# Causal mask of the transposed scores: from a selection on GpSimd to one 512-column matmul on TensorE

## The chip, the cores and the metric

The kernel runs on one core of one Trainium2 chip. The core has five engines that run side by side, each through its own instructions in order: TensorE (PE, with PEld for its weight loads), VectorE (DVE), ScalarE (ACT), GpSimd (POOL) and SyncE (SP), which here only issues transfers. They wait for one another through semaphores. TensorE writes to PSUM, which has eight banks of 128 x 512 float32; the other buffers lie in SBUF. The metric is the device time of the program in microseconds (us), lower is better.

## The reference

Eight blocks b of 128 tokens of width 128 go through two layers. Only the first attention is touched by the change:

```python
qh = (q @ W_q.T).reshape(b, s, H, DK).transpose(0, 2, 1, 3)   # H = 16 heads of DK = 8
kh = (k @ W_k.T).reshape(b, s, H, DK).transpose(0, 2, 1, 3)
vh = (v @ W_v.T).reshape(b, s, H, DK).transpose(0, 2, 1, 3)
scores = jnp.einsum('bhqd,bhkd->bhqk', qh, kh)
causal = jnp.triu(jnp.ones((s, s), bool), k=1)
scores = jnp.where(causal, -jnp.inf, scores)
attn = jax.nn.softmax(scores / np.sqrt(DK).astype(np.float32), axis=-1)
ctx = jnp.einsum('bhqk,bhkd->bhqd', attn, vh)
...
return ctx @ W_o.T + b_o
```

After it come, for each block, a feed-forward layer with ternary weights and rounded activations, an attention with one head, and then, over all blocks, a mixture of 8 experts with a residual multilayer perceptron. A layer norm stands ahead of each.

## The kernel before

**The first attention.** The 16 heads of a block are worked on in 4 units u of 4 heads (`HU`). The queries and keys are split into high, middle and low bfloat16 parts, written to DRAM and read back so that the parts of one head stand on 48 neighbouring partitions: heads of even units on partitions 0 to 47, of odd units on 64 to 111 (`unit_cols`: side = u % 2, first partition 64 * side). For each unit:

- `scores{u}` (L1012, L1015): one bfloat16 matmul of 128 x 512 columns writes a causal mask (0 or -1e30) into the bank, with the identity as its weights, and four matmuls of 128 columns add the scores, queries on partitions. They serve only for the row maxima: `max{u}` on DVE (L737).
- `max_h`, `max_m` on POOL (L387, L391) split the negated maxima in two bfloat16 parts, `turn_max` on PE (L1024) transposes them, `copy_nm` on ACT (L515) copies them to `nm_t`, and `put_m` on SP (L250) puts them as two more rows next to the queries (rows 48 and 49 of each side) by two transfers.
- `scores_t{u}` (L1037): four matmuls of 50 rows x 128 columns give the scores less the maximum, transposed: keys on partitions, queries along the 512 columns.
- `exp{u}` on ACT (L524) writes the exponentials into one of four buffers `pr`; `mask{u}` on POOL (L398) sets those with key > query to zero in place, by an affine selection over 128 x 512 float32; `values{u}` on PE (L1055, L1060) multiplies by the values and by ones, eight recorded matmuls each (float32 takes two passes).
- `recip_c`, `div_c` (L747, L754) divide, `out_proj` (L1069) projects, `x1` (L760) adds.

**The rest of a block.** Feed-forward: statistics, `rstd_f`, `shift_f` on POOL (L409, L413, L421), `norm_f` (L535), `amax_f`, `step_f`, `round_f`, `turn_fq` (L1082), `gate` (L1089), `up` (L1095), `up_t` (L798), `turn_ft` (L1102), `down` (L1112). Then the second attention (`turn_ax` L1120, `att_scores` L1125 and L1126, `turn_p` L1132, `att_values` L1139), `turn_z`, `logits`.

**What sets the order.** All engines run orders that are written out by hand (`PE_ORDER`, `ACT_ORDER`, `DVE_ORDER`, `POOL_ORDER`, `SP_ORDER`), in which the steps of several blocks are interleaved; `name:b` is a step of block b, and `@k` in PE's the bank that it writes. SP issues writes and reads of queries and keys, the `put_m` of blocks 0 to 3, then the large loads, `load_iw` (2 MB) right ahead of `put_m:4` and `load_res`, `load_ow` (2 MB) behind it. After the blocks POOL scatters the tokens to the experts' slots (L444), and the experts run (L1209, L643, L1220), then come the gathers (L465) and the last sums.

Of the kernel before, what the change touches and what calls it, by code (L numbers as in the profile page):

```python
# [8 lines left out]
BF16 = mybir.dt.bfloat16  # L9
# [9 lines left out]
HU = 4  # L19
# [21 lines left out]
def gated_flamingo(nc, a):  # L41
    ctx = ExitStack()
    with ctx:
        def sb(name, shape, dt=F32):
            return ctx.enter_context(nc.sbuf_tensor(name, shape, dt))
# [4 lines left out]
        def dram(name, shape, dt):  # L50
# [28 lines left out]
        before_b = sb("before_b", [P, P], BF16)  # L79
        mask_b = sb("mask_b", [P, HU, P], BF16)  # L80
        half_neg = sb("half_neg", [P, 2])
        ranks = sb("ranks", [P, E])
# [90 lines left out]
            s_ready max_done nm_split nmt_ready nm_copied m_in0 m_in1  # L173
            st_ready exp_done masked pv_done c_div wo_ready x1_done
            f_var f_rstd f_norm f_inv f_scl round_ready fqt_ready fqt_copied gate_ready up_ready
# [134 lines left out]
        def _(g):  # L310
# [31 lines left out]
            def make_mask(b):  # L342
# [7 lines left out]
                                channel_multiplier=1).then_inc(s["mask_made"], 1)  # L350

            def zero_v(i):
                at = SLOT - DK + 2 * H * SLOT * i
                g.memset(v_st[:, (at if i else 0):at + 2 * H * SLOT], 0.0).then_inc(
                    s["vst_zero"], 1)
# [33 lines left out]
            def max_m(b):  # L389
                needs(("max_h", b))  # L390
                g.tensor_tensor(nm_p[:, b % 2, :, 1, :], nmax[:, b % 2], nm_p[:, b % 2, :, 0, :],  # L391
                                ALU.subtract).then_inc(s["nm_split"], 1)

            def mask_unit(u):
                def step(b):
                    n = NU * b + u
                    g.wait_ge(s["exp_done"], n + 1)
                    g.affine_select(out=pr[:, n % 4, :, :], in_=pr[:, n % 4, :, :],  # L398
                                    compare_op=ALU.is_ge, fill=0.0, base=0,
                                    pattern=[[0, HU], [1, P]],  # L400
                                    channel_multiplier=-1).then_inc(s["masked"], 1)
                return step

# [34 lines left out]
            def scatter(b):  # L438
                g.wait_ge(s["idx_ready"], GROUP_OF[b] + 1)
                if b == 0:  # L440
# [7 lines left out]

            steps_of = {"pow0": pow0, "make_mask": make_mask, "zero_v": zero_v,
                        "make_one": make_one, "make_zeros": make_zeros,  # L450
# [6 lines left out]
                        "scatter": scatter}  # L457
            steps_of.update({f"mask{u}": mask_unit(u) for u in range(NU)})
            for name, b in POOL_ORDER:
# [501 lines left out]
        def _(pe):  # L961
            last_use = {}

            def take(k, reader, count):
                if k in last_use:
                    pe.wait_ge(s[last_use[k][0]], last_use[k][1])
                last_use[k] = (reader, count)
                return bank[k]
# [59 lines left out]
            def scores_t(u):  # L1028
                def step(b):
                    n = NU * b + u  # L1030
                    side, hp = unit_cols(u)
                    rows_ = slice(64 * side, 64 * side + ROWS + MROW)
                    if u == 0:
                        pe.wait_ge(s[f"m_in{b % 2}"], 32 * (b // 2 + 1))
                    o = take(BANK[f"scores_t{u}", b], "exp_done", n + 1)
                    for j in range(HU):
                        last = pe.matmul(o[:, P * j:P * j + P], k_st[rows_, b, hp + j, :],  # L1037
                                         q_st[rows_, b, hp + j, :], start=True, stop=True)
                    last.then_inc(s["st_ready"], 1)
                return step  # L1040


            def values(u):
                def step(b):
                    n = NU * b + u
                    if u == 0:
                        pe.wait_ge(s["v_copied"], b // 2 + 1)
                        if b == 0:
                            pe.wait_ge(s["onest_made"], 1)
                    o = (take(BANK["values0", b], "c_div", b + 1) if u == 0  # L1050
                         else bank[BANK["values0", b]])
                    pe.wait_ge(s["masked"], n + 1)
                    for j in range(HU):
# [178 lines left out]
def banks(text):  # L1232
# [96 lines left out]
    scale_bo:0 add_bo:0 add_bo:1 pow0:6 add_bo:2 pow0:7 add_bo:3 add_bo:4 add_bo:5 zero_v:2  # L1329
    zero_v:3 add_bo:6 add_bo:7 make_routing:0 make_zeros:0 max_h:0 max_m:0 max_h:1 max_m:1  # L1330
    mask0:0 mask1:0 mask2:0 mask3:0 mask0:1 mask1:1 max_h:2 max_m:2 mask2:1 mask3:1 rstd_f:0
    mask0:2 mask1:2 max_h:3 max_m:3 shift_f:0 mask2:2 rstd_f:1 mask3:2 shift_f:1 max_h:4 max_m:4
    scl_f:0 scl_f:1 mask0:3 mask1:3 mask2:3 mask3:3 rstd_f:2 shift_f:2 mask0:4 mask1:4 scl_d:0
    mask2:4 mask3:4 max_h:5 max_m:5 scl_d:1 rstd_f:3 shift_f:3 scl_f:2 max_h:6 max_m:6 mask0:5
    mask1:5 scl_f:3 rstd_f:4 shift_f:4 mask2:5 rstd_a:0 mask3:5 shift_a:0 rstd_a:1 shift_a:1
    mask0:6 mask1:6 max_h:7 max_m:7 scl_d:2 mask2:6 mask3:6 scl_d:3 scl_f:4 rstd_f:5 shift_f:5
    rstd_a:2 shift_a:2 scl_f:5 rstd_f:6 shift_f:6 rstd_a:3 mask0:7 mask1:7 mask2:7 mask3:7
    shift_a:3 scl_d:4 scl_d:5 scl_f:6 rstd_f:7 shift_f:7 rstd_a:4 shift_a:4 rstd_a:5 shift_a:5
    rstd_e:0 scl_f:7 shift_e:0 rstd_e:1 shift_e:1 scl_d:6 scl_d:7 rstd_e:2 shift_e:2 rstd_a:6
    shift_a:6 rstd_a:7 shift_a:7 rstd_e:3 shift_e:3 rstd_e:4 shift_e:4 rstd_e:5 shift_e:5  # L1340
    rstd_e:6 shift_e:6 rstd_e:7 scatter:0 shift_e:7 scatter:1 scatter:2 scatter:3 scatter:4
    scatter:5 scatter:6 scatter:7""")

# [45 lines left out]
```

## Time and profile before

| what | value |
|---|---|
| median of 3 runs | 186.98 us (185.52, 186.98, 187.20) |
| profiled execution: its own time | 186.54 us |
| its span from the first to the last instruction | 184.4 us |
| mean granted TensorE clock of the span | 0.79 of full speed |
| PE busy | 144.0 us (78%) |
| DVE, POOL, ACT busy | 115.0, 97.3, 88.7 us |

How to read it: the span is what the rows of the trace cover; 2.1 us of the execution's own time lie around it. Times in rows are microseconds from the start of the span. A matmul's recorded length holds its way through the array, so the pitch between two starts, and not the length, says what one costs when they follow each other. The clock is given in tenths or as a share: 1.00 is 2.4 GHz and 0.50 is 1.2 GHz.

### The profile page before, as it was taken

The page shows a single profiled execution, that of the slowest core. Times are in us where ns is not written, and L with a number is a line of the kernel's source. Part 1 is how long each engine was busy: PE and PEld are TensorE (multiplying, and loading weights), DVE is VectorE, ACT ScalarE, POOL GpSimd, SP SyncE. Part 2 cuts the span into 40 slices and gives each one's busy share as a digit, 9 for nine tenths or more (in the row PEclk, how much of TensorE's full clock was granted, in tenths as well). Part 3 has the DMA queues.
Part 4 walks back from the last instruction along what each step waited for, and adds up shares of the span by engine and source line. Part 5 has one row for each costly group of instructions (what it writes and reads, how often), then busy time and mean ns, then how long its engine had stood idle before and what let it go on. Part 6 is the DMA issues. An engine that isn't in the chain of part 4 may idle for free.

```text
span 184.4 us, 4004 instructions
## 1 busy us (share of the span) xinstructions
PE 144.0 (78%) x1302; PEld 99.3 (54%) x1302; DVE 115.0 (62%) x357; ACT 88.7 (48%) x228; POOL 97.3 (53%) x223
## 2 busy tenths in 40 slices
PE   1399597999895921999988796689956994999990
PEld 1387233566553501575566473476644333899890
DVE  2289767797980540889997998775452382523335
ACT  2145301363333410656677977867732667465200
POOL 8899930093564320427885857828768630054600
PEclk9999855559965795799969999755555597899997
DMA  5935655354545999900000000000001004001043
GB/s 175 277 96 139 160 146 125 92 125 134 124 95 148 238 426 419 413 36 2 5 2 4 3 2 4 0 0 0 0 2 47 29 13 115 0 20 39 15 128 114
DMA packets 21204, 18.03 MB, mean 98 GB/s; under 512 B 14684, under 2 KB 18168, under 8 KB 20928
## 3 DMA queue, kind: packets, MB, share of 16 engines
q1 hardware_dynamic: 20096, 16.36, 29.5%
q0 software_dynamic: 512, 0.76, 1.3%
q10 hardware_dynamic: 576, 0.66, 1.0%
q8 instruction: 11, 0.18, 0.4%
q14 instruction: 9, 0.07, 0.1%
HBM read 12.22 MB, written 5.78 MB: 98 GB/s over the span
## 4 chain that ended last, share of the span: by engine, by line
PE 26%; SPq 23%; POOL 15%; DMA 11%; issue 11%; DVE 7%; ACT 4%; POOLq 0%; DVEq 0%; ACTq 0%
SPq L228 11%; SPq L240 8%; DMA q_st<-nm_t 5%; PE bank L1102 3%; PE bank L1055 3%; SPq L250 3%; POOL disp_dram L444 3%; PE bank L1209 3%; PE bank L1220 3%; PE bank L1060 2%; POOL rs L413 2%; PE bank L1139 2%; DMA part<-disp_dram 2%; POOL k_st L333 2%; DMA moe<-moe_dram 2%
## 5 line engine op out<-in xcount | busy, mean ns | idle before, releaser
L398 POOL TENSOR_SCALAR_AFFINE_SELECT pr<-pr 128x512 f32<-128x512 f32 x32 | 20.7, 667 | 21.9 <-ACT pr L524 21.9
L524 ACT ACTIVATE pr<-bank 128x512 f32<-128x512 f32 x32 | 18.0, 596 | 23.3 <-PE bank L1037 21.6
L737 DVE TENSOR_REDUCE nmax<-bank 128x4 f32<-128x512 f32 x32 | 21.3, 686 | 5.6 <-PE bank L1015 5.5
L1037 PE MATMUL bank<-q_st,k_st 50*128 50x128 bf16 x128 | 10.4, 251 | 10.0 <-DMA q_st<-nm_t 9.8
L1055 PE MATMUL bank<-pr,v_st 128*32 128x128 f32 x256 | 16.5, 337 | 1.4 <-POOL pr L398 1.4
L465 POOL DMA_INDIRECT moe_dram<-zeros,tok_i x8 | 7.8, 972 | 16.9 <-DVE zeros L931 13.3
L1012 PE MATMUL bank<-mask_b,ident_b 128*128 128x512 bf16 x32 | 15.2, 476 | 1.7 <-DMA q_st<-q_dram 1.7
L413 POOL TENSOR_TENSOR rs<-ve,half_neg 128x1 f32<-128x1 f32 (+1 forms) x24 | 14.8, 619 | 2.0
L1060 PE MATMUL bank<-pr,one_st 128*32 128x128 f32 x256 | 15.8, 325 | 0.0
L1015 PE MATMUL bank<-k_st,q_st 48*128 48x128 bf16 x128 | 15.4, 254 | 0.0
L1015 PEld LDWEIGHTS bank<-k_st,q_st 48*128 48x128 bf16 x128 | 8.7, 108 | 10.5 <-issue 10.5
L1037 PEld LDWEIGHTS bank<-q_st,k_st 50*128 50x128 bf16 x128 | 6.7, 108 | 13.5 <-DMA q_st<-nm_t 10.6
L643 ACT ACTIVATE h_t<-bank,cols 128x128 f32<-128x128 f32 x32 | 9.0, 372 | 6.9 <-PE bank L1209 6.9
L409 POOL TENSOR_SCALAR ve<-mv 128x1 f32<-128x1 f32 x24 | 5.3, 223 | 12.6 <-DVE mv L772 11.3
L747 DVE RECIPROCAL den<-bank 128x128 f32<-128x128 f32 x8 | 7.6, 953 | 6.0 <-PE bank L1060 6.0
L798 DVE SCALAR_TENSOR_TENSOR ft<-bank,fa,ft 128x512 f32<-128x512 f32 x8 | 6.0, 751 | 8.0 <-issue 7.5
L1055 PEld LDWEIGHTS bank<-pr,v_st 128*32 128x32 f32 x256 | 7.5, 128 | 5.3 <-issue 3.8
L1170 PE MATMUL bank<-a_t,w_res 128*128 128x512 f32 x16 | 10.3, 801 | 0.0
L444 POOL DMA_INDIRECT disp_dram<-z_tok,put_i x8 | 8.1, 1011 | 4.0 <-issue 4.0
L1060 PEld LDWEIGHTS bank<-pr,one_st 128*32 128x32 f32 x256 | 9.8, 137 | 0.3
L1209 PE MATMUL bank<-xn_t,iw 128*128 128x128 f32 x64 | 9.3, 296 | 0.0
L1220 PE MATMUL bank<-ow,h_t 128*128 128x128 f32 x64 | 8.7, 278 | 0.7 <-ACT h_t L643 0.7
(174 smaller groups left out, 356.4 us busy)
## 6 DMA issues: line engine op xcount, KB each, us to landing
iw<-iw_in SPq DMA_DIRECT2D x1, 2048.0 KB, 14.2
ow<-ow_in SPq DMA_DIRECT2D x1, 2048.0 KB, 17.3
k_st<-k_dram SPq DMA_DIRECT2D x16, 96.0 KB, 2.2
q_st<-q_dram SPq DMA_DIRECT2D x16, 96.0 KB, 2.3
w_raw<-w_ffn_in SPq DMA_DIRECT2D x1, 768.0 KB, 7.2
k_dram<-part SPq DMA_DIRECT2D x8, 96.0 KB, 1.9
q_dram<-part SPq DMA_DIRECT2D x8, 96.0 KB, 2.0
rows<-rows_in SPq DMA_DIRECT2D x1, 576.0 KB, 6.8
```

Source lines behind the costliest of these rows:

```text
L228: sp.dma_start(dr[b, p:p + count].rearrange("r p t -> p r t"), src).then_inc(s[f"{out_sem}{b % 2}"], 16)
L240: sp.dma_start(st_[64 * side:64 * side + ROWS, b, :, :], dr[b].rearrange("r (d s h) t -> s (r d) h t", d=DK, s=2)[side]).then_inc(s[f"qk_i ...
L398: g.affine_select(out=pr[:, n % 4, :, :], in_=pr[:, n % 4, :, :], compare_op=ALU.is_ge, fill=0.0, base=0, pattern=[[0, HU], [1, P]], chann ...
L413: mark((k, "rstd", b), g.tensor_tensor(rs[:, k, b, 0:n], v_[:, 0:n], half_neg[:, 0:n], ALU.pow))
L524: act.activation(pr[:, n % 4, :, :], bank[BANK[f"scores_t{u}", b]][:, :].rearrange("p (j q) -> p j q", j=HU), ACT.Exp, scale=float(DK) ** ...
L737: v.tensor_reduce(nmax[:, b % 2, side, hp:hp + HU], bank[BANK[f"scores{u}", b]][:, :].rearrange("p (j k) -> p j k", j=HU), AX.X, ALU.max, ...
L1012: pe.matmul(o[:, :], ident_b[:, :], mask_b[:, :, :].rearrange("p j k -> p (j k)"), start=True, stop=False)
L1015: last = pe.matmul(o[:, P * j:P * j + P], q_st[rows_, b, hp + j, :], k_st[rows_, b, hp + j, :], start=False, stop=(j == HU - 1))
L1037: last = pe.matmul(o[:, P * j:P * j + P], k_st[rows_, b, hp + j, :], q_st[rows_, b, hp + j, :], start=True, stop=True)
L1055: pe.matmul(o[SLOT * j:SLOT * j + SLOT, 0:P], v_st[:, at:at + SLOT], pr[:, n % 4, j, :], start=(u == 0), stop=(u == NU - 1), skip_group_ch ...
L1060: last = pe.matmul(o[SLOT * j:SLOT * j + SLOT, P:2 * P], one_st[:, at:at + SLOT], pr[:, n % 4, j, :], start=False, stop=(u == NU - 1), ski ...
L1209: last = pe.matmul(bank[e % 2][:, P * k:P * k + P], iw[:, e, P * k:P * k + P], d_t[:, e, :], start=True, stop=True)
```

## The change

The mask moves from the exponentials to the scores under them. A second mask tile `mask_tb` (0 where key <= query, else -1e30; keys on partitions) is made once by POOL. Each `scores_t{u}` now begins with a matmul of `mask_tb`, 512 columns, with the identity as its weights, into its bank, and its four matmuls add to it. The exponentials of masked places are then zero. `mask{u}` is gone from POOL, and `values{u}` waits for `exp{u}` itself. The orders of PE, ACT, DVE and SP are unchanged; POOL's is the old one without the 32 `mask` steps and with `make_mask_t` ahead of `make_routing`.

```diff
+        mask_tb = sb("mask_tb", [P, HU, P], BF16)
...
+            def make_mask_t(b):
+                then(g.memset(mask_tb[:, :, :], 0.0))
+                g.affine_select(out=mask_tb[:, :, :], in_=mask_tb[:, :, :], compare_op=ALU.is_ge,
+                                fill=NEG, base=0, pattern=[[0, HU], [1, P]],
+                                channel_multiplier=-1).then_inc(s["maskt_made"], 1)
...
-            def mask_unit(u):
-                def step(b):
-                    n = NU * b + u
-                    g.wait_ge(s["exp_done"], n + 1)
-                    g.affine_select(out=pr[:, n % 4, :, :], in_=pr[:, n % 4, :, :],
-                                    compare_op=ALU.is_ge, fill=0.0, base=0,
-                                    pattern=[[0, HU], [1, P]],
-                                    channel_multiplier=-1).then_inc(s["masked"], 1)
-                return step
...
+                    if n == 0:
+                        pe.wait_ge(s["maskt_made"], 1)
                     o = take(BANK[f"scores_t{u}", b], "exp_done", n + 1)
+                    pe.matmul(o[:, :], ident_b[:, :], mask_tb[:, :, :].rearrange("p j q -> p (j q)"),
+                              start=True, stop=False)
                     for j in range(HU):
                         last = pe.matmul(o[:, P * j:P * j + P], k_st[rows_, b, hp + j, :],
-                                         q_st[rows_, b, hp + j, :], start=True, stop=True)
+                                         q_st[rows_, b, hp + j, :], start=False,
+                                         stop=(j == HU - 1))
...
-                    pe.wait_ge(s["masked"], n + 1)
+                    pe.wait_ge(s["exp_done"], n + 1)
```

On PE, at `scores_t0:4` and `scores_t1:4`, the first steps behind the second `put_m` wait, the order before was (L1037 the transposed scores, L1095 `up:0` and `up:1`, L1055 and L1060 `values2:3` and `values3:3`):

```order
118 L1037 MATMUL bank<-q_st,k_st 128x128 x8
119 L1095 MATMUL bank<-w_tern,fq_t 128x512 x2
120 L1055 MATMUL bank<-pr,v_st 32x128 x4
121 L1060 MATMUL bank<-pr,one_st 32x128 x4
122 L1055 MATMUL bank<-pr,v_st 32x128 x4
```

and is in the changed kernel (L1034 is the new mask matmul, L1096 the `up`, L1056 and L1061 the `values`):

```order
143 L1034 MATMUL bank<-mask_tb,ident_b 128x512
144 L1037 MATMUL bank<-q_st,k_st 128x128 x4
145 L1034 MATMUL bank<-mask_tb,ident_b 128x512
146 L1037 MATMUL bank<-q_st,k_st 128x128 x4
147 L1096 MATMUL bank<-w_tern,fq_t 128x512 x2
148 L1056 MATMUL bank<-pr,v_st 32x128 x4
```

Eight matmuls in a row, four on each side of the array's rows, are now two fours with a matmul over all 128 rows ahead of each.

On POOL, in the stretch where `mask2:5` and `mask3:5` stand between the normalisation steps (L409, L413 `rstd`, L421 `shift`), the order before was:

```order
91 L409 TENSOR_SCALAR ve<-mv 128x1
92 L413 TENSOR_TENSOR rs<-ve,half_neg 128x1
93 L421 TENSOR_SCALAR nmr<-mv,rs 128x1
94 L398 AFFINE_SELECT pr<-pr 128x512
95 L409 TENSOR_SCALAR ve<-mv 128x1
96 L413 TENSOR_TENSOR rs<-ve,half_neg 128x1
97 L398 AFFINE_SELECT pr<-pr 128x512
98 L421 TENSOR_SCALAR nmr<-mv,rs 128x1
```

and is now (L406, L410, L418 are the same three lines):

```order
84 L406 TENSOR_SCALAR ve<-mv 128x1
85 L410 TENSOR_TENSOR rs<-ve,half_neg 128x1
86 L418 TENSOR_SCALAR nmr<-mv,rs 128x1
87 L406 TENSOR_SCALAR ve<-mv 128x1
88 L410 TENSOR_TENSOR rs<-ve,half_neg 128x1
89 L418 TENSOR_SCALAR nmr<-mv,rs 128x1
```

The two selections are gone and the three steps of the next normalisation (`rstd_a:0`, `shift_a:0`) follow the ones before directly.

## Rows read from the trace of the kernel before

**Rows 1.** The page: busy times, and the shares of the chain that ended last.
```profile
PE 144.0 (78%) x1302; PEld 99.3 (54%) x1302; DVE 115.0 (62%) x357; ACT 88.7 (48%) x228; POOL 97.3 (53%) x223
...
PE 26%; SPq 23%; POOL 15%; DMA 11%; issue 11%; DVE 7%; ACT 4%; POOLq 0%; DVEq 0%; ACTq 0%
```

**Rows 2.** Busy time by stretch: PE, PEld, DVE, ACT, POOL (instructions), clock, DMA share, GB/s.
```profile
65.50:73.10 7.60, 0.00 (x0) 0.00 (x0) 1.32 (x3) 0.00 (x0) 0.77 (x2) 0.76 1.02 426
73.10:83.40 10.30, 10.28 (x152) 6.53 (x153) 8.32 (x21) 5.33 (x11) 3.87 (x10) 0.85 0.55 234
83.40:93.30 9.90, 8.82 (x107) 5.05 (x105) 9.36 (x25) 7.06 (x17) 7.90 (x22) 1.00 0.01 3
93.30:96.70 3.40, 3.40 (x50) 2.59 (x53) 3.23 (x8) 2.30 (x5) 3.09 (x8) 0.50 0.00 0
...
117.20:147.90 30.70, 24.99 (x113) 16.50 (x112) 15.49 (x73) 18.82 (x52) 20.28 (x45) 0.50 0.04 12
```

**Rows 3.** The page's costliest groups: the selection (count, busy us, mean ns, idle before).
```profile
L398 POOL TENSOR_SCALAR_AFFINE_SELECT pr<-pr 128x512 f32<-128x512 f32 x32 | 20.7, 667 | 21.9 <-ACT pr L524 21.9
```

**Rows 4.** Timeline of PE at 0.50 (first four) and 1.00: start, length, line.
```profile
33.47 0.61 PE L1012 MATMUL bank<-mask_b,ident_b 128*128 128x512 bf16 x1
...
34.55 0.61 PE L1012 MATMUL bank<-mask_b,ident_b 128*128 128x512 bf16 x1
...
57.73 0.62 PE L1037 MATMUL bank<-q_st,k_st 50*128 50x128 bf16 x8 [2.17 <-DMA q_st<-nm_t]
58.27 0.29 PE L1024 MATMUL bank<-ident_b,nm_p 128*32 128x128 bf16 x1
...
47.19 0.41 PE L1037 MATMUL bank<-q_st,k_st 50*128 50x128 bf16 x8
47.53 0.39 PE L1012 MATMUL bank<-mask_b,ident_b 128*128 128x512 bf16 x1
47.85 0.39 PE L1015 MATMUL bank<-k_st,q_st 48*128 48x128 bf16 x4
48.17 0.39 PE L1012 MATMUL bank<-mask_b,ident_b 128*128 128x512 bf16 x1
```

**Rows 5.** Timelines of PE, ACT and SP at units 0:0 to 1:1 and `put_m:2`.
```profile
35.50 1.92 PE L1037 MATMUL bank<-q_st,k_st 50*128 50x128 bf16 x24
37.62 0.66 PE L1055 MATMUL bank<-pr,v_st 128*32 128x128 f32 x8 [0.20 <-POOL pr L398]
...
43.22 0.26 ACT L515 COPY nm_t<-bank 32x128 bf16<-32x128 bf16 x1 [2.38 <-PE bank L1024]
...
44.66 1.27 SPq L250 DMA_DIRECT2D q_st<-nm_t  x2
```

**Rows 6.** The chain in order of time, from `put_m:4` on.
```profile
62.98 10.09 DMA q_st<-nm_t
...
83.37 0.97 DVE den L747
```

**Rows 7.** Timeline of PE, DVE, POOL and ACT, 73 to 93.3 us.
```profile
73.12 0.62 PE L1037 MATMUL bank<-q_st,k_st 50*128 50x128 bf16 x8 [7.62 <-DMA q_st<-nm_t]
73.67 1.04 PE L1095 MATMUL bank<-w_tern,fq_t 128*128 128x512 bf16 x2
...
86.13 0.23 PE L1024 MATMUL bank<-ident_b,nm_p 128*32 128x128 bf16 x1 [0.28 <-POOL nm_p L391]
...
89.33 0.75 DVE L798 SCALAR_TENSOR_TENSOR ft<-bank,fa,ft 128x512 f32<-128x512 f32 x1 [0.28 <-PE bank L1095]
...
91.93 0.49 ACT L535 ACTIVATE ax<-x,nmr,rs 128x128 f32<-128x128 f32 x1 [1.26 <-POOL nmr L421]
...
93.28 0.66 PE L1055 MATMUL bank<-pr,v_st 128*32 128x128 f32 x8
```

**Rows 8.** Timeline of PE at the last block's transposed scores.
```profile
102.85 0.41 PE L1037 MATMUL bank<-q_st,k_st 50*128 50x128 bf16 x8
...
105.83 0.43 PE L1055 MATMUL bank<-pr,v_st 128*32 128x128 f32 x8 [1.18 <-POOL pr L398]
```

More of the change, by code:

```diff
@@ L173, in gated_flamingo @@
             s_ready max_done nm_split nmt_ready nm_copied m_in0 m_in1
-            st_ready exp_done masked pv_done c_div wo_ready x1_done
+            st_ready exp_done maskt_made pv_done c_div wo_ready x1_done
             f_var f_rstd f_norm f_inv f_scl round_ready fqt_ready fqt_copied gate_ready up_ready
@@ L447, in scatter @@
                     oob_is_err=False).then_inc(s["put_out"], 16)
-            steps_of = {"pow0": pow0, "make_mask": make_mask, "zero_v": zero_v,
+            steps_of = {"pow0": pow0, "make_mask": make_mask, "make_mask_t": make_mask_t, "zero_v": zero_v,
                         "make_one": make_one, "make_zeros": make_zeros,
@@ L457, in _ @@
                         "scatter": scatter}
-            steps_of.update({f"mask{u}": mask_unit(u) for u in range(NU)})
             for name, b in POOL_ORDER:
@@ L1329 @@
     scale_bo:0 add_bo:0 add_bo:1 pow0:6 add_bo:2 pow0:7 add_bo:3 add_bo:4 add_bo:5 zero_v:2
[L1330 to L1342, printed above, removed]
+    zero_v:3 add_bo:6 add_bo:7 make_mask_t:0 make_routing:0 make_zeros:0 max_h:0 max_m:0 max_h:1
+    max_m:1 max_h:2 max_m:2 rstd_f:0 max_h:3 max_m:3 shift_f:0 rstd_f:1 shift_f:1 max_h:4
+    max_m:4 scl_f:0 scl_f:1 rstd_f:2 shift_f:2 scl_d:0 max_h:5 max_m:5 scl_d:1 rstd_f:3
+    shift_f:3 scl_f:2 max_h:6 max_m:6 scl_f:3 rstd_f:4 shift_f:4 rstd_a:0 shift_a:0 rstd_a:1
+    shift_a:1 max_h:7 max_m:7 scl_d:2 scl_d:3 scl_f:4 rstd_f:5 shift_f:5 rstd_a:2 shift_a:2
+    scl_f:5 rstd_f:6 shift_f:6 rstd_a:3 shift_a:3 scl_d:4 scl_d:5 scl_f:6 rstd_f:7 shift_f:7
+    rstd_a:4 shift_a:4 rstd_a:5 shift_a:5 rstd_e:0 scl_f:7 shift_e:0 rstd_e:1 shift_e:1 scl_d:6
+    scl_d:7 rstd_e:2 shift_e:2 rstd_a:6 shift_a:6 rstd_a:7 shift_a:7 rstd_e:3 shift_e:3 rstd_e:4
+    shift_e:4 rstd_e:5 shift_e:5 rstd_e:6 shift_e:6 rstd_e:7 scatter:0 shift_e:7 scatter:1
+    scatter:2 scatter:3 scatter:4 scatter:5 scatter:6 scatter:7""")
 def layout(i):
```

## The prediction

> **What bounds the kernel now.** I read the page's busy times and its chain first [rows 1]: PE is busy for 78% of the span, but only 26% of the chain that ended last is PE's, 23% is SP issuing transfers and 11% is transfers. So what PE work costs depends on where it is put, and I went through the span by stretches. Up to 63 us the chain is SP, issuing almost without a gap. It ends in `put_m:4`, whose small transfer sits behind the 2 MB load and takes 10.09 us [rows 6]; PE has no instruction at all from 65.5 to 73.1 us [rows 2]. That is the largest cushion in the kernel. From 73.1 to 83.4 us PE is busy for 10.28 of 10.30 us [rows 2] and the chain is its own until `recip_c:4` at 83.37 [rows 6]. From there to 108 us DVE is nearly full (9.36 of 9.90 us in the first stretch) and PE, DVE, POOL and ACT take turns on the chain. From 117.2 to 147.9 PE runs at clock 0.50 [rows 2] on work that the change doesn't touch.
>
> **What is removed.** 32 selections, 20.7 us on POOL [rows 3]. The waits for them are few: `values0:0` waited 0.20 us [rows 5], and `values0:7` 1.18 us [rows 8]. Between them the orders have other PE work between `exp` and `values`. They cost more by standing ahead of small POOL steps: `mask2:5` and `mask3:5` (0.67 us each by the mean [rows 3]) sit between the steps of `shift_a:0`, for which ACT idled 1.26 us at 91.93 [rows 7]. So at most 1.26 us there and 1.18 us at the last block are to be had.
>
> **What is added.** 32 matmuls of 512 columns, and, less plainly, the loss of an overlap. The same form exists: a `scores` unit (mask and four matmuls) has a pitch of 48.17 - 47.53 = 0.64 us at full clock and 34.55 - 33.47 = 1.08 at half [rows 4]. The transposed units have no mask, and two of opposite sides run through each other: the x8 at 47.19 is over at 47.53, 0.34 us for a pair, and at half clock 58.27 - 57.73 = 0.54 [rows 4]. I take the `scores` unit's pitch for each changed unit. A pair then goes from 0.34 to 1.28 us (+0.94) at full clock, from 0.54 to 2.16 (+1.62) at half. The mask alone, from its start to the next matmul, is 47.85 - 47.53 = 0.32 us [rows 4], so a unit that stood alone gains 0.32, and the pair's other 0.3 us is the lost overlap. The bounds of this cost: below, the mask's 0.32 a unit with the overlap kept (+0.64 a pair); above, 1.62.
>
> The pages name the mechanism. The Trainium skill, TensorE: Matmul & The Clock Gate, section The mechanism, says that a weight load overlaps matmuls in flight only when it targets other row groups. By that rule the mask matmul over all 128 rows parts each pair, and the trace's 0.34 against 0.64 agrees; if the overlap were kept, the forecast below would be about 0.6 us lower at `scores_t0:4` and `scores_t1:4`.
>
> POOL's making of the new mask costs two instructions near 22 us; the next POOL step waits for DVE's maxima anyway, and `scores_t0:0` comes 13 us later. I cost it at nothing; without the cover it is about 1.3 us, two selections' worth.
>
> **Up to 73 us.** The six units that start at 35.50 and are over at 37.62 (x24 [rows 5]) would take 6 x 1.08 = 6.5 us at half clock, so PE falls 4.3 us behind; behind it lie 17 us of PE work and two waits. `turn_max:2` comes late, and through `copy_nm:2` (over at 43.48, while SP issued `put_m:2` at 44.66 [rows 5]) it has 1.2 us of margin before SP is late. What DVE and PE do between gives back some (values at the full clock, which the denser stream may bring earlier): I come to a `copy_nm:2` 1 to 2 us late, which makes SP 0 to 0.9 us late. What SP loses, the 2 MB load and `put_m:4` lose too. Term: **+0.4** (0 to +2). All the rest of PE's lateness falls into the idle 7.6 us.
>
> **73 to 83 us.** `scores_t0:4` and `scores_t1:4` stand ahead of `up:0` at 73.67, in a part at half clock [rows 7]. DVE's work behind `up:0` is what ends at 83.37. Term: **+1.6** (+0.9 at full clock). The two later units of block 4 add to PE, but DVE is late by as much.
>
> **83 to 93 us.** Four units of block 5 stand alone between other work: 4 x 0.32 = 1.3, less the 0.28 that PE waited for the maxima's parts at 86.13 [rows 7]. `up_t:2` on DVE had waited for `up:2` 0.28 us [rows 7], so PE's lateness passes on: **+1.0**. Block 6 needs 4 x 0.64 = 2.6 us from the end of `scores3:7` (about 91.2) to `values2:5` at 93.28 [rows 7], which was 2.1, with waits for a bank's exponentials in it: **+0.6**. Here the 1.26 us that POOL gives back to ACT disappears, since the exponentials now wait for PE.
>
> **93.3 to 96.7 us.** PE was full at clock 0.50 [rows 2], after a stretch in which it had been idle for 9.90 - 8.82 = 1.1 us. With masks there it has no gap, and I take it that the clock stays at 1.00: 3.4 us of such work would take 1.7; allowing for steps that wait for ACT, **-1.5** (bounds 0 and -1.7).
>
> **Block 7.** Four units from 102.85 to `values0:7` at 105.83 [rows 8]: two pairs add 1.9, the wait of 1.18 is gone, and the four `values` are no longer spaced by POOL at 0.6 us. **-0.2**, and DVE, full here, holds the rest of the lateness.
>
> **Sum** against the execution's own time: 186.54 + 0.4 + 1.6 + 1.0 + 0.6 - 1.5 - 0.2 = 188.4 us. That execution is 0.44 us under the median of the runs shown; I leave the forecast at **188.4**.
>
> **The rivals.**
> *The clock gives nothing back.* When it falls depends on gaps that I can't place to a microsecond. If the stretch behind `scores_t3:6` runs at 0.50 as before, the -1.5 is lost: 189.9 us, and up to 190.8 if block 6's units are also at half clock for a part. For it: the stretches of one busy engine here show both levels within 25 us [rows 2]. Against: PE will be denser. Chance 0.20.
> *The early lateness goes through SP.* If PE stays at half clock until 42 us and `copy_nm:2`, or the parts of queries and keys that the same engines make, are 3 us late, SP and the load move by 2: 188.4 + 1.6 = 190.0. For it: only 1.2 us of margin at `put_m:2`. Chance 0.13.
> *The other side: POOL's leg was the true bound.* If PE's lateness is taken up by its own waits between 83 and 108, what stays is 0.4 + 0.9 (pair at full clock) and the gains 1.26 and part of 1.18 count: 186.54 + 1.3 - 2.0 = 185.8, no slower than before. It decides where exp0:6 starts: it started at 92.33, and this rival needs the four units of block 6 to be in time for ACT there. To be faster by over 1%, some PE work of the long half-clock stretch (24.99 us busy [rows 2]) must also come to run at full clock. Against: PE was 8.82 of 9.90 us busy there and gets 1.3 more. Chance 0.25.
> *The forecast*, slower by 0.5 to 2.5 us, own range 187.4 to 189.4: chance 0.42.
>
> **How the numbers follow.** A measurement of this kernel tells about 1% from no change, that is 185.1 and 188.85 us around 186.98. Of the forecast's 0.42 I put 0.25 below 188.85; of the third rival's 0.25, 0.18 within and 0.07 below; of the others 0.02 within. Faster 0.07, same 0.45, slower 0.48. The range reaches from the third rival's middle to the first's upper end: 185.8 to 190.8.
>
> **What would show it.** In the changed trace: the pair at the second `put_m` wait taking about 2.1 us (or 1.3) instead of 0.54; the new 512-column matmul at 0.32 us from its start to the next at full clock; PE's empty stretch ahead of it shorter, its end moved by less than 1 us; `up:0` late by 1.6; ACT's wait for POOL at `norm_a:0` gone and one for PE in its place at `exp0:6`; clock 1.00 where it was 0.50 from 93.3 to 96.7. I am wrong if pairs still overlap, if the end of the stall moves by over 1 us, or if the chain from 83 to 108 us has moved less than 1 us against that end.

## The result, and the profile after

The changed kernel takes 192.69 us (median of 4 runs, 191.19 to 196.31) against 186.69 for the kernel before (185.52 to 187.20): a ratio of 1.030 with a 95% interval of 1.022 to 1.039. It is slower, by 6 us where 2 were forecast, and it lies outside the range given (185.8 to 190.8). Ratios here and below leave out executions over 1.5% above the fastest of the same kernel; medians hold them all. The first profiled execution was the longest of the four (196.31 us), so the rows below are of a second profile of the same kernel, labelled e1, whose execution took 193.04 us.

| stretch | before | changed (e1) | difference |
|---|---|---|---|
| `put_m:2` issued by SP | 44.66 | 47.33 | +2.7 |
| `put_m:4` has landed, PE's empty stretch ends | 73.1 | 76.1 | +3.0 |
| from there to `recip_c:4` on DVE | 10.3 | 13.4 | +3.1 |
| from there to `recip_c:7` | 25.0 | 25.1 | +0.1 |
| from there to the end of the span | 76.1 | 76.3 | +0.2 |
| span | 184.4 | 190.9 | +6.5 |

The two stretches that were to move moved by 3.0 and 3.1 us, three times the 2.0 that I gave them together (0.4 and 1.6), and the long one behind them, on which I had spent four terms, didn't move.

The page of the changed kernel, its busy times and its chain [rows 1 before]:

```profile
PE 149.6 (78%) x1320; PEld 100.6 (53%) x1334; DVE 113.7 (60%) x357; ACT 89.0 (47%) x228; POOL 78.4 (41%) x193
...
PE 40%; POOL 13%; DMA 12%; SPq 12%; issue 10%; DVE 9%; ACT 2%; POOLq 0%; DVEq 0%; ACTq 0%
...
L1034 PE MATMUL bank<-mask_tb,ident_b 128*128 128x512 bf16 x29 | 13.0, 448 | 0.0
```

POOL lost 18.9 us of work and PE gained 5.6 in busy time (recorded lengths overlap, so this is less than what was added; 29 of the 32 mask matmuls are in the records). PE's share of the chain went from 26 to 40%, SP's from 23 to 12%: up to `put_m:2` the chain now runs through PE, where before it ran through SP, and behind it through SP as before. The same view by stretches (PE, PEld, DVE, ACT, POOL, clock, DMA share, GB/s), cut at the events of the table, to be read beside [rows 2]:

```profile
67.80:76.10 8.30, 0.00 (x0) 0.00 (x0) 1.24 (x3) 0.00 (x0) 0.67 (x2) 0.76 1.03 418
76.10:89.50 13.40, 12.41 (x152) 7.54 (x156) 8.41 (x20) 5.42 (x10) 1.39 (x6) 0.76 0.40 170
89.50:114.60 25.10, 24.09 (x329) 15.09 (x331) 22.56 (x64) 18.71 (x44) 12.22 (x38) 1.00 0.01 3
...
123.40:154.10 30.70, 25.06 (x113) 16.50 (x112) 15.29 (x73) 18.78 (x52) 20.30 (x45) 0.50 0.04 12
```

The empty stretch of PE didn't shrink: it is 8.3 us, 0.7 more than before, because its end moved along. Behind it the mean clock is 0.76 (0.85 before). In the third row PE is busy for 24.1 of 25.1 us, 2 us more than before the change, and DVE for 22.6 as before, and the length is the same.

How the first 3 us come about stands in the timelines of PE, ACT and SP and at the end in the chain (start, length):

```profile
41.27 0.61 PE L1034 MATMUL bank<-mask_tb,ident_b 128*128 128x512 bf16 x1
41.81 0.61 PE L1037 MATMUL bank<-q_st,k_st 50*128 50x128 bf16 x4
42.35 0.65 PE L1056 MATMUL bank<-pr,v_st 128*32 128x128 f32 x8
...
46.78 0.23 PE L1020 MATMUL bank<-ident_b,nm_p 128*32 128x128 bf16 x1
46.94 0.39 PE L1034 MATMUL bank<-mask_tb,ident_b 128*128 128x512 bf16 x1
47.26 0.39 PE L1037 MATMUL bank<-q_st,k_st 50*128 50x128 bf16 x4
47.59 0.39 PE L1034 MATMUL bank<-mask_tb,ident_b 128*128 128x512 bf16 x1
...
47.05 0.26 ACT L511 COPY nm_t<-bank 32x128 bf16<-32x128 bf16 x1 [1.47 <-PE bank L1020]
...
47.33 1.27 SPq L251 DMA_DIRECT2D q_st<-nm_t  x2
...
65.72 10.38 DMA q_st<-nm_t
```

The sixth masked unit is over at 42.35 where six unmasked ones were at 37.6 [rows 5]; `turn_max:2` (L1020) comes at 46.78, `copy_nm:2` ends at 47.31 and SP, which before had been busy with something else until 44.66, issues `put_m:2` at 47.33, at once. From there to `put_m:4` SP issues without a break, so all of it is late, the 2 MB load with it (47.33 to 65.05 us; 17.7 us before as well), and the small transfer behind that load takes its 10.4 us as before (10.09 [rows 6]).

### The profile page after: what moved, and what is told of

It is laid out like the page before. It is cut to its first block, busy times and chain, and to the rows that moved or that the text cites. A ratio compares the mean times of both kernels' runs of the same rounds, so it can differ in the third digit from the quotient of the medians.

```text
span 194.2 us, 4025 instructions
## 1 busy us (share of the span) xinstructions
PE 152.0 (78%) x1320; PEld 102.3 (53%) x1334; DVE 113.3 (58%) x357; ACT 89.0 (46%) x228; POOL 78.0 (40%) x193
## 3 DMA queue, kind: packets, MB, share of 16 engines
HBM read 12.22 MB, written 5.78 MB: 93 GB/s over the span
## 4 chain that ended last, share of the span: by engine, by line
PE 41%; POOL 12%; DMA 12%; DVE 10%; SPq 10%; issue 10%; ACT 2%; POOLq 0%; DVEq 0%; ACTq 0%
PE bank L1011 6%; DMA q_st<-nm_t 5%; SPq L229 5%; PE bank L1037 4%; PE bank L1210 4%; PE bank L1008 4%; PE bank L1034 4%; PE bank L1056 3%; PE bank L1221 3%; PE bank L1061 3%; POOL disp_dram L441 3%; PE bank L1103 2%; SPq L241 2%; POOL rs L410 2%; SPq L251 2%
## 5 line engine op out<-in xcount | busy, mean ns | idle before, releaser
L520 ACT ACTIVATE pr<-bank 128x512 f32<-128x512 f32 x32 | 18.9, 596 | 33.9 <-PE bank L1037 29.7
L1037 PE MATMUL bank<-q_st,k_st 50*128 50x128 bf16 x128 | 14.7, 246 | 10.0 <-DMA q_st<-nm_t 9.8
L406 POOL TENSOR_SCALAR ve<-mv 128x1 f32<-128x1 f32 x24 | 5.3, 219 | 26.2 <-DVE mv L768 25.0
L410 POOL TENSOR_TENSOR rs<-ve,half_neg 128x1 f32<-128x1 f32 (+1 forms) x24 | 14.8, 618 | 2.0
L1056 PE MATMUL bank<-pr,v_st 128*32 128x128 f32 x256 | 15.2, 314 | 0.0
L1061 PE MATMUL bank<-pr,one_st 128*32 128x128 f32 x256 | 14.8, 308 | 0.0
L461 POOL DMA_INDIRECT moe_dram<-zeros,tok_i x8 | 7.8, 970 | 17.0 <-DVE zeros L927 14.2
L1037 PEld LDWEIGHTS bank<-q_st,k_st 50*128 50x128 bf16 x128 | 8.3, 104 | 10.1 <-issue 10.1
L1034 PE MATMUL bank<-mask_tb,ident_b 128*128 128x512 bf16 x29 | 13.2, 456 | 0.0
L394 POOL CAST nm_p<-nmax 128x16 bf16<-128x16 f32 x8 | 1.7, 212 | 27.8 <-DVE nmax L733 27.8
L1008 PE MATMUL bank<-mask_b,ident_b 128*128 128x512 bf16 x24 | 11.7, 487 | 0.0
L432 POOL TENSOR_SCALAR fa<-fa,w_step 128x1 f32<-128x1 f32 x8 | 2.4, 294 | 19.6 <-DVE fa L807 19.6
L1034 PEld LDWEIGHTS bank<-mask_tb,ident_b 128*128 128x128 bf16 x32 | 3.2, 99 | 13.1 <-DMA q_st<-nm_t 9.4
L1210 PEld LDWEIGHTS bank<-xn_t,iw 128*128 128x128 f32 x64 | 9.0, 220 | 0.6 <-issue 0.6
```

The lines of the kernel that those rows point to most:

```text
L410: mark((k, "rstd", b), g.tensor_tensor(rs[:, k, b, 0:n], v_[:, 0:n], half_neg[:, 0:n], ALU.pow))
L520: act.activation(pr[:, n % 4, :, :], bank[BANK[f"scores_t{u}", b]][:, :].rearrange("p (j q) -> p j q", j=HU), ACT.Exp, scale=float(DK) ** ...
L1008: pe.matmul(o[:, :], ident_b[:, :], mask_b[:, :, :].rearrange("p j k -> p (j k)"), start=True, stop=False)
L1034: pe.matmul(o[:, :], ident_b[:, :], mask_tb[:, :, :].rearrange("p j q -> p (j q)"), start=True, stop=False)
L1056: pe.matmul(o[SLOT * j:SLOT * j + SLOT, 0:P], v_st[:, at:at + SLOT], pr[:, n % 4, j, :], start=(u == 0), stop=(u == NU - 1), skip_group_ch ...
L1061: last = pe.matmul(o[SLOT * j:SLOT * j + SLOT, P:2 * P], one_st[:, at:at + SLOT], pr[:, n % 4, j, :], start=False, stop=(u == NU - 1), ski ...
```

## The experiments

The kernel before and all fourteen that were run, with the events that the argument uses. "Clock rises" is the first time after 30 us at which the granted clock goes from 0.50 to 1.00, and the second number how long after the end of PE's empty stretch it does so again. One profile a run stands behind these events. Medians of a call stand beside that call's own runs of the kernel before: 187.60 (e1 to e4), 188.28 (e5 to e8), 188.18 (e9 to e12), 187.56 (e13, e14).

| run | median us | `put_m:2` | stretch ends | to `recip_c:4` | to `recip_c:7` | clock rises |
|---|---|---|---|---|---|---|
| before | 186.69 | 44.7 | 73.1 | 10.3 | 25.0 | 42.1; +3.1 |
| changed, first profile | 192.69 | 48.1 | 77.0 | 16.8 | 25.1 | 46.8; +14.1 |
| e1 changed | 193.94 | 47.3 | 76.1 | 13.4 | 25.1 | 44.9; +6.3 |
| e2 blocks 0-3 only | 192.00 | 47.8 | 76.2 | 10.6 | 25.7 | 46.3; +4.2 |
| e3 blocks 4-7 only | 193.17 | 44.7 | 72.9 | 16.8 | 25.1 | 42.8; +14.3 |
| e4 both masks | 191.52 | 48.0 | 76.6 | 12.5 | 25.1 | 46.7; +4.2 |
| e5 maxima first | 192.09 | 43.4 | 74.7 | 13.1 | 25.1 | 46.1; +5.6 |
| e6 pairs | 188.45 | 44.6 | 73.8 | 12.0 | 25.0 | 40.0; +3.8 |
| e7 before, filled | 186.35 | 44.2 | 72.2 | 9.8 | 24.9 | 44.1; +6.0 |
| e8 changed, filled | 192.73 | 47.8 | 76.8 | 13.4 | 25.1 | 46.0; +10.1 |
| e9 mask twice | 196.98 | 49.7 | 78.3 | 14.2 | 27.2 | 46.7; +6.0 |
| e10 before, pairs | 188.26 | 43.4 | 73.2 | 10.4 | 27.5 | 38.9; +3.4 |
| e11 e10, filled | 186.86 | 45.4 | 74.3 | 10.8 | 25.1 | 42.1; +8.7 |
| e12 e6 with all pairs, filled | 187.12 | 43.9 | 72.2 | 12.6 | 24.8 | 37.6; +9.8 |
| e13 e6, sides in turn | 188.66 | 44.3 | 73.5 | 12.2 | 25.0 | 40.8; +4.8 |
| e14 e7 again | 186.27 | 44.2 | 72.9 | 9.8 | 24.9 | 41.4; +6.0 |

Two things move from profile to profile with nothing changed in them. The span behind `recip_c:7`, which no edit touches, lies between 74.5 us (e11) and 77.2 (e3); it is 76.1 in the kernel before, 77.1 in e2 and 75.1 in e6. And the clock: e7 and e14 are one kernel and rise at 44.1 and 41.4, and the two profiles of the changed kernel rise 6.3 and 14.1 us behind the stretch. So neither a profile's total nor its rise can carry a difference of 2 us alone. The events ahead of it can: the four profiles without early masks (the kernel before, e3, e7, e14) issue `put_m:2` at 44.2 to 44.7 and end the stretch at 72.2 to 73.1, and the five profiles with them in their old order (the first, e1, e2, e4, e8) at 47.3 to 48.1 and 76.1 to 77.0.

**e1, the changed kernel again.**

> The changed kernel once more, for a profile beside the kernel before on the same chip. Theory SP (PE's lateness at 42 us makes copy_nm:2 late, SP waits at put_m:2, and the 2 MB load and put_m:4 move with it): put_m:2 is issued 3 to 4 us later than before (44.66), the first matmul after PE's empty stretch comes 3 to 4 us after 73.1, total 191 to 193 us. Rival theory CLOCK (the time is lost behind the stall, where PE's matmuls run at half clock for longer): that first matmul moves by under 1.5 us and the 4 to 5 us come between it and recip_c:7.

Neither theory alone holds: the stretch ends 3.0 us later (SP's part) and another 3.1 us lie between it and `recip_c:4` (CLOCK's part). Ratio 1.027 (1.018 to 1.037).

**e2 and e3, one half each.** The edit, in a kernel in which both ways of masking are there and POOL's order has the selections of the `ON_POOL` blocks alone:

```diff
+ON_PE = (0, 1, 2, 3)        # e3: (4, 5, 6, 7)
+ON_POOL = (4, 5, 6, 7)      # e3: (0, 1, 2, 3)
...
+                    if b in ON_PE:
+                        pe.matmul(o[:, :], ident_b[:, :],
+                                  mask_tb[:, :, :].rearrange("p j q -> p (j q)"),
+                                  start=True, stop=False)
...
+                    if b in ON_POOL:
+                        pe.wait_ge(s["masked"], NU * sum(q < b for q in ON_POOL) + u + 1)
+                    else:
+                        pe.wait_ge(s["exp_done"], n + 1)
```

> Mask matmul for blocks 0 to 3 only, selections on POOL for blocks 4 to 7. Theory SP: nearly all of the loss up to the stall is here: 3.5 to 4 us over the kernel before, 190 to 191 us. Rival CLOCK: under 1.5 us over it, about 187.5 us.

> Mask matmul for blocks 4 to 7 only, selections on POOL for blocks 0 to 3. Theory SP: the stall ends at 73 us as before, and what is left is the cost behind it, 1 to 2.5 us: 188 to 189 us. Rival CLOCK: 4 to 6 us over the kernel before, about 191.5 us.

e2 took 192.00 us, a ratio of 1.025 (1.020 to 1.031), and e3 193.17, 1.024 (1.012 to 1.035). The halves separate cleanly in the events: with masks only in blocks 0 to 3 the stretch ends at 76.2 and the way to `recip_c:4` is that of the kernel before (10.6); with masks only in blocks 4 to 7 it ends at 72.9 and the way is long. The early half is SP's and the early units' alone, as theory SP said. The late half cost more than SP's theory allowed (1 to 2.5 us) and fits CLOCK's 4 to 6, though its executions spread from 190.28 to 194.03 and the profiled one is the longest, so the 16.8 us are above what the kernel mostly takes. The two medians don't add up to e1's: e2's span is 5.2 us over that of the kernel before, of which 3.1 lie ahead of the stretch's end and 1.7 behind `recip_c:4`, where its blocks have no masks. e3's stretch behind the end, beside e2's:

```profile
72.90:89.70 16.80, 15.44 (x154) 9.21 (x158) 8.56 (x21) 5.45 (x11) 1.45 (x6) 0.57 0.35 147
```

```profile
76.20:86.80 10.60, 10.10 (x149) 6.62 (x152) 8.40 (x20) 5.27 (x10) 3.81 (x10) 0.80 0.55 232
```

The same DVE work (8.56 and 8.40 us) takes 16.8 us in e3, at a mean clock of 0.57, and 10.6 in e2 at 0.80: what stretches it is PE, with the masks and, mostly, at half clock. How much of that half clock is the masks' doing, this one execution doesn't show.

**e4, both masks.** The mask matmul in all blocks, and the selections on POOL kept (`ON_PE` and `ON_POOL` both hold 0 to 7 in the kernel of e2, and POOL's order has all its selections back).

> The mask matmul in every unit and the selections on POOL kept as well, so that only TensorE's part is added. If the selections' removal is worth what I forecast at most (1.26 us at norm_a:0 and 1.18 us at values0:7), this is 1 to 2.5 us slower than the changed kernel, 193.5 to 195 us. If it is worth nothing because PE is late there anyway, it equals the changed kernel within 0.5 us.

191.52 us, ratio 1.023 (1.018 to 1.029), not above the changed kernel. Its stretches:

```profile
76.60:89.10 12.50, 11.58 (x153) 7.30 (x157) 8.35 (x21) 5.42 (x10) 3.88 (x10) 0.83 0.47 199
89.10:114.20 25.10, 24.10 (x326) 14.55 (x328) 22.56 (x64) 18.47 (x43) 19.26 (x50) 1.00 0.01 3
```

POOL is busy for 19.26 us in the second, 12.22 in e1, and both take 25.1 us. Taking the selections off POOL is worth nothing here that these runs can show. e4 also gives the cleanest price of the masks behind the stretch: its clock rises 4.2 us behind the end, as e2's does, and it needs 12.5 - 10.6 = 1.9 us more. The other 0.9 us of e1 (13.4) go with a rise 2.1 us later.

**e5, the maxima first.** In the changed kernel, PE's, ACT's and DVE's orders around `turn_max:2`:

```diff
-scores_t3:0@4 scores_t0:1@1 scores_t1:1@5 values0:0@3 values1:0 scores3:2@0 values2:0 values3:0 scores0:3@6 turn_max:2@7
+scores_t3:0@4 scores3:2@0 scores_t0:1@1 scores_t1:1@5 turn_max:2@7 values0:0@3 values1:0 values2:0 values3:0 scores0:3@6
...
-exp3:0 exp0:1 exp1:1 mid:7 hi:8 copy_nm:2 exp2:1 exp3:1 mid:8
+exp3:0 copy_nm:2 mid:7 hi:8 mid:8 exp0:1 exp1:1 exp2:1 exp3:1
...
-max3:2 lo:7 recip_c:0 div_c:0 max0:3 rest:8 lo:8
+max3:2 lo:7 rest:8 recip_c:0 div_c:0 lo:8 max0:3
```

> The changed kernel with scores3:2 moved ahead of the last two of the six transposed units, turn_max:2 ahead of values0:0, copy_nm:2 ahead of exp0:1 and the split of the last key part moved up with it. If it is PE's lateness at turn_max:2 that holds SP, put_m:2 is issued within 0.5 us of the kernel before (44.7), the stall ends at 73 to 73.8 us and the total falls by 3 us against the changed kernel (about 189.5 us). If SP is held by something else, the stall still ends after 76 us.

`put_m:2` came early (43.36), but only half of the delay at the stretch's end went away (74.7). The next `put_m` is late instead, again issued as soon as ACT's copy (56.44 to 56.69) is there:

```profile
43.36 1.27 SPq L251 DMA_DIRECT2D q_st<-nm_t  x2
56.72 1.30 SPq L251 DMA_DIRECT2D q_st<-nm_t  x2
```

So PE's lateness is what holds SP, and it is large enough to reach SP at two places. The total, 192.09 us, isn't separated from e1's 193.94 of another call; the expected 3 us weren't there. That part of the expectation is a miss.

**e6, pairs.** Two transposed units are written as one step, with both masks ahead, where they follow each other in PE's order (12 of 16 pairs; units 2 and 3 of blocks 3 and 4 and all four of block 5 stay single):

```diff
+                    for w in (u, u + 1):
+                        n = NU * b + w
+                        o = take(BANK[f"scores_t{w}", b], "exp_done", n + 1)
+                        pe.matmul(o[:, :], ident_b[:, :],
+                                  mask_tb[:, :, :].rearrange("p j q -> p (j q)"),
+                                  start=True, stop=False)
+                        outs.append(o)
+                    for j in range(HU):
+                        for w, o in zip((u, u + 1), outs):
+                            side, hp = unit_cols(w)
+                            rows_ = slice(64 * side, 64 * side + ROWS + MROW)
+                            last = pe.matmul(o[:, P * j:P * j + P], k_st[rows_, b, hp + j, :],
+                                             q_st[rows_, b, hp + j, :], start=False,
+                                             stop=(j == HU - 1))
```

> The changed kernel with each pair of transposed units written as mask, mask, then the eight matmuls of both sides in turn, where they follow each other. If a pair's cost is two masks plus a lost overlap, the pair takes about 0.98 us at full clock (1.30 in the changed kernel) and 1.6 at half (2.16), and the total falls by 1 to 2 us. If units with a mask of their own keep the clock at half, it also rises earlier than 44.9 us and earlier than 6.3 us behind the stall, and it falls by 2 to 3 us. If the overlap doesn't come back, nothing moves.

188.45 us, ratio 1.003 (0.999 to 1.008): the same work, mask matmuls and all, is level with the kernel before to within 1% and clearly below the changed one. PE's timeline of two pairs and SP's `put_m:2`:

```profile
35.59 1.04 PE L1054 MATMUL bank<-mask_tb,ident_b 128*128 128x512 bf16 x2
36.56 0.61 PE L1062 MATMUL bank<-q_st,k_st 50*128 50x128 bf16 x8
37.10 1.04 PE L1054 MATMUL bank<-mask_tb,ident_b 128*128 128x512 bf16 x2
...
44.59 1.27 SPq L251 DMA_DIRECT2D q_st<-nm_t  x2
```

A pair takes 37.10 - 35.59 = 1.51 us at half clock, 2.16 in the changed kernel; the eight matmuls behind the two masks take 0.54, as eight unmasked ones did [rows 4]. The overlap is back. The six units save 2 us, the clock rises at 40.0, `put_m:2` is in time and the stretch ends at 73.8. Up to `recip_c:7` this profile is still 2.4 us behind that of the kernel before (110.7 and 108.4 us), and 1.0 of it comes back in the span behind, so a small loss may be left that the total doesn't show.

**e7 and e14, PE's empty stretch filled, without the change.** In the kernel before:

```diff
-scores_t0:4@1 scores_t1:4@4 up:0@3 up:1@7 values2:3 values3:3
+up:0@3 up:1@7 values2:3 values3:3 scores_t0:4@1 scores_t1:4@4
```

> The kernel before (selections on POOL, no mask matmul) with up:0, up:1, values2:3 and values3:3 moved on PE ahead of scores_t0:4, into PE's empty stretch of 7.6 us. If PE and DVE behind the stall bound the time, 2 to 3 us faster than the kernel before (about 184.5 us). If the stretch is bound otherwise, within 1 us of it.

> The kernel of e7 once more, for a narrower interval against the kernel before. e7 gave 0.9967 with an interval that holds 1. If its gain of 1 us up to recip_c:4 is real, the ratio is 0.990 to 0.997; if e7 only met a luckier clock, it is 0.997 to 1.003.

e7: 186.35 us, 0.997 (0.991 to 1.002); e14, the same kernel in more runs: 186.27, 0.993 (0.988 to 0.998). By e14's interval it is faster than the kernel before by 0.7%, 1 us and not the 2 to 3 expected. The stretches of e14:

```profile
66.50:72.90 6.40, 0.03 (x4) 0.00 (x0) 2.85 (x6) 0.00 (x0) 0.00 (x0) 0.67 1.01 410
72.90:82.70 9.80, 8.99 (x115) 6.31 (x118) 5.33 (x14) 5.22 (x10) 3.75 (x10) 0.69 0.58 243
```

PE has 1.3 us less to do behind the stretch than before (8.99 us busy, 10.28 before), but the mean clock there fell from 0.85 to 0.69, and 9.8 us remain of 10.3.

**e8, the same in the changed kernel.**

> The same four steps moved in the changed kernel. If the 3.2 us that the mask matmuls add between the end of the stall and recip_c:4 are PE work at half clock, the stretch shrinks from 13.4 us to 9 to 10.5 us and the total by 3 to 4 us (about 189 to 190 us); the end of the stall stays at 76 us.

192.73 us: no gain, a miss. The steps (0.97 us of `up` and 4 x 0.43 of `values`, 2.7 us at half clock) did leave the stretch behind the end, and the clock took back what they gave:

```profile
76.80:90.20 13.40, 13.40 (x122) 7.47 (x123) 5.33 (x14) 5.44 (x10) 1.10 (x5) 0.62 0.43 181
```

30 matmul records fewer than e1's, the same 13.4 us, at a mean clock of 0.62 where e1 had 0.76.

**e9, the mask twice.**

```diff
                     pe.matmul(o[:, :], ident_b[:, :], mask_tb[:, :, :].rearrange("p j q -> p (j q)"),
                               start=True, stop=False)
+                    pe.matmul(o[:, :], ident_b[:, :], mask_tb[:, :, :].rearrange("p j q -> p (j q)"),
+                              start=False, stop=False)
```

> The changed kernel with the new mask matmul issued twice in a row in each transposed unit: 0.43 us more PE work a unit at half clock, 0.21 at full, and no weight load of 48 or 50 rows behind the second that isn't there already. Theory FORM (units of one mask and four matmuls of one side leave the array unfed behind the mask for part of their time, and the clock stays at half while they follow each other): with a longer unbroken part the clock rises earlier than in the changed kernel (44.9 to 46.8 us, and 4 to 14 us behind the stall), and the total is at most 1 us above it, perhaps below. Rival WORK (the mask matmuls cost their own time alone): the clock rises where it did and the total is 3 to 6 us above the changed kernel.

196.98 us, 1.052 (1.044 to 1.061), 3 to 4 us above the changed kernel, and the clock rose at 46.7 and 6.0 us behind the stretch, within what the changed kernel's two profiles show (44.9 and 46.8; 6.3 and 14.1). FORM, as I had put it, falls: with a longer unbroken part the clock should have come up earlier. WORK (the masks cost their own time) holds: a second mask makes everything up to `put_m:2` another 2.4 us late.

**e10, e11, e12, pairs elsewhere.** e10 pairs the old masked `scores` units in the kernel before, in the manner of e6; e11 adds e7's move; e12 has the change, both kinds of units paired, and e7's move.

> The kernel before, selections on POOL, with neighbouring scores units of opposite sides (those with the old mask matmul) written as mask, mask, eight matmuls in turn. Theory FORM: the clock rises earlier than 42.1 us, and behind the stall, where three units with a mask stand, PE gains 0.3 us a pair: total 1 to 2 us below the kernel before. Rival WORK: 0 to 0.5 us below it, since SP bounds the time up to the stall.

> The same with up:0, up:1, values2:3 and values3:3 also moved into PE's empty stretch. If the two gains add, 2 to 3 us below the kernel before and the fastest of all; if DVE bounds the stretch behind the stall, no more than 1 us below e10.

> The change with both kinds of units paired and the same four steps moved. e6 stood 4 us below the changed kernel and level with the kernel before; from here another 1 to 3 us: 186 to 187.5 us. If it comes out above e11, the mask on TensorE still costs more than the selections on POOL, whose removal e4 showed to be worth nothing.

Ratios 1.004 (0.996 to 1.011), 0.998 (0.990 to 1.005) and 0.998 (0.991 to 1.005): none can be told from the kernel before. In e10 the clock did rise early (38.9), as FORM said, but the 1 to 2 us that it was to bring didn't come; the 2 to 3 us expected of e11 didn't either. e12 lies within the 186 to 187.5 us expected of it and isn't told from e11. In e10 the clock fell twice between `recip_c:4` and `recip_c:7` (at 86.7 and 107.2), and that stretch is 27.5 us. e12 shows that the change can be had at a loss under 1% or none; e14 stays the only one below the kernel before, and it doesn't have the change.

**e13, is it the alternation?** As e6, with the four matmuls of one side and then the four of the other:

```diff
-                    for j in range(HU):
-                        for w, o in zip((u, u + 1), outs):
+                    for w, o in zip((u, u + 1), outs):
+                        for j in range(HU):
```

> As e6 (mask, mask, then eight matmuls), but the four matmuls of one side first and the four of the other behind them, as the unmasked pairs of the kernel before stand. If the order of the eight doesn't matter (the weight loads of the other side go ahead by themselves), the pair takes 1.5 us at half clock as in e6, the clock rises by 40 to 41 us, put_m:2 is issued at 44.7 and the total is within 1 us of e6 (188.5). If the alternation is what makes the overlap or lifts the clock, pairs take over 1.9 us, the clock rises after 44 us and the total is 191 us or more.

188.66 us, a pair 1.52 us at half clock, clock up at 40.8: in all of these the same as e6, and 0.2 us from it in the total. Taking the sides in turn isn't needed; what counts is that no full-height matmul stands between the two fours. Against its own call's runs of the kernel before (187.56) the ratio is 1.011 (1.003 to 1.020): a loss of about 1%, where e6 showed none. The two intervals overlap, so what pairs still cost lies somewhere from nothing to 1%.

## Why the prediction was wrong

- **The price of a unit: right.** Forecast 2.16 us a pair at half clock and 1.28 at full; measured 1.08 a unit at half (41.27 to 42.35) and 0.65 at full. The two masks and the lost overlap are both in it: e6, with the overlap back and the masks kept, takes 1.51 for a pair.
- **"Up to 73 us: +0.4": wrong, measured +3.0, and outside the bounds of 0 to +2.** I had seen the mechanism, and even the margin of 1.2 us at `put_m:2`. The step that failed is what the steps between the six units and `turn_max:2` give back, "values at the full clock, which the denser stream may bring earlier". PE was 4.7 us late behind the six units (42.35 against 37.62; forecast 4.3) and still 3.8 at `turn_max:2` (46.78 against 42.95): it gave back 0.9 us where I had counted on 2.3 to 3.3. The clock came later and not earlier: at 44.9 us in e1 and 46 to 47 in the other runs with masked single units, against 41.4 to 44.1 in the four profiles without masks there (the kernel before, e3, e7, e14), so that 2.55 of those 4.43 us ran at half. That is not all of it. Estimated from these rows, the same steps wholly at full clock would take 3.2 us, `copy_nm:2` would be 2.5 us late and SP about 1.4, so even then the term would have been above +0.4. The rival "the early lateness goes through SP" was the true case; I gave it 0.13 and 2 us. e2 shows this cost alone, e3 its absence, and e5 that it would reach SP at `put_m:3` if not at `put_m:2`, a second wait that I had left out by taking all lateness but `put_m:2`'s as hidden.
- **"73 to 83 us: +1.6": too small, +3.1.** `up:0` came 1.6 us later than before as counted from the stretch's end (78.31 - 76.10 against 73.67 - 73.12), so the first pair was priced right. The step that failed is "The two later units of block 4 add to PE, but DVE is late by as much", which put them at nothing. In e1 the chain stays on PE from the landing to `recip_c:4`, and their two masks are on it (start, length):

```profile
81.20 0.54 PE bank L1034
...
83.66 0.32 PE bank L1034
```

  At an equal rise of the clock all masks of this stretch are worth 1.9 us (e4 against e2). What is left of the 3.1 goes with the clock, at half until 6.3 us behind the stretch's end and not 3.1, and whether the masks cause that is open.
- **"83 to 93: +1.0 +0.6", "93.3 to 96.7: -1.5", "block 7: -0.2": together -0.1, measured +0.1.** The clock did stay at 1.00 there, as taken. The four terms are not shown one by one. In fourteen of the sixteen profiles the stretch from `recip_c:4` to `recip_c:7` is within 24.8 to 25.7 us, with the masks on PE, on POOL or on both, and DVE busy for 22.5 of it. The one with masks twice and the one whose clock fell twice are the exceptions. PE idled for 2.9 us of it before and for 1.0 in e1, so it had room for PE's work; that DVE and the waits around it set its length is argued and not tested. Nor are the room and the clock told apart: all ten profiles with masks there have the clock at 1.00 throughout, and all six without (the kernel before, e2, e7, e10, e11 and e14) have over 3 us of it at half, as the -1.5 supposed. The room is nearly used up in e1: with the second masks of e9, 12 x 0.22 = 2.6 us of work (0.22 us from one mask's start to the other's, 94.03 and 94.25 in e9), the stretch is 2.1 us longer.
- **The selections: worth nothing, right for the reason given.** ACT's wait of 1.26 us for POOL at `norm_a:0` went and one for PE at `exp0:6` took its place; e4 puts the selections back and loses nothing.

```profile
97.53 0.48 ACT L531 ACTIVATE ax<-x,nmr,rs 128x128 f32<-128x128 f32 x1
...
98.96 1.25 ACT L520 ACTIVATE pr<-bank 128x512 f32<-128x512 f32 x2 [0.94 <-PE bank L1037]
```

- **The rival on the other side** needed PE to be in time behind 83 us. The stretch did take PE's work without getting longer, so half of its mechanism was there; the loss ahead of it, 6.1 us, was almost five times the 1.3 that it had allowed.
- **Of the signs of being wrong** one came: the stall's end moved by over 1 us.

What stays open is why the clock stays at half for longer. Early, runs of single masked units go with it (rise at 44.9 to 46.8 us in seven of seven profiles), the unmasked kernel rises at 41.4 to 44.1, pairs at 37.6 to 40.8 (e6, e12 and e13), and more time in the mask alone (e9) changes nothing. Behind the stretch the form doesn't sort the runs: single masks rise 4.2 us behind it in e4 and 10.1 in e8, pairs 3.8 in e6 and 9.8 in e12, and runs without masks there between 3.1 and 6.0 (the kernel before, e2, e7, e14). Which property of the stream decides wasn't isolated, and since two profiles of one kernel differ by 8 us there, the long waits of e3 and e8 may be chance.

## What to carry to other kernels

Matmuls on the two halves of the array's rows run through each other only while nothing of full height stands between them. Whoever adds a full-height matmul to each puts a second cost beside its own, and gets it back by issuing the full-height ones together ahead (2.16 to 1.51 us a pair, and the ratio from 1.027 to 1.003, or 1.011 in e13). A slack of 1 us at a wait of the queue that issues the transfers is no cushion when the engine ahead of it falls 4 us behind, however long that engine stands empty later: its end moves too. A fuller engine did keep its clock (no fall between `recip_c:4` and `recip_c:7` in ten of ten profiles with masks there), but it didn't get it back earlier: work that stands at half clock is best priced at half clock.

## What the runs showed of the hardware

- The granted clock stayed at 0.50 while PE was busy without a gap: in e8 from 34 to 46 us, with `scores` units, then six single units of a 512-column mask and four 50-row matmuls, then `values`, and for 10.1 us behind the empty stretch. In the kernel before it did so from 34 to 42.1, but for 0.2 us. I had expected that a fuller PE would bring the rise earlier. The Trainium skill, TensorE: Matmul & The Clock Gate, section What's actually happening, ties the clock to how busy the PE has recently been. The kernel before fits that behind its empty stretch (up 3.1 us behind it); e8, with PE busy for all of the 10.1 us, doesn't fit it by busy time alone.
- Moving 2.7 us of PE work out of a stretch can leave its length unchanged, because the clock comes up later (e8: 13.4 and 13.4 us at clocks of 0.76 and 0.62).
- A 4 KB transfer issued behind a 2 MB load takes 10.1 to 10.4 us to land, in the kernel before as in the changed one, so any lateness of the queue that issues them moves its landing too.
- Beside POOL's selections DVE's operations on 128x512 elements took longer. The same one of them, `w_raw` from `w_raw`, took 0.74 us at 37.01 in the kernel before, and 0.42 at 37.25 in e1, where POOL was idle:

```profile
37.01 0.74 DVE L722 TENSOR_SCALAR w_raw<-w_raw 128x512 f32<-128x512 f32 x1
```

```profile
37.25 0.42 DVE L718 TENSOR_SCALAR w_raw<-w_raw 128x512 f32<-128x512 f32 x1
```
